# Self-attention on one core: output projection by row tiles, value product in three fp32r passes behind the scores

**Profiler page.** One profiled execution on the slowest core, in us unless ns is written; L12 is line 12 of the kernel. 1 busy time (PEld: TensorE's weight loads), 2 busy tenths in 40 slices (PEclk: granted clock), 3 DMA queues, 4 the chain that ended last, 5 costly groups with the idle time before them and its releaser, 6 DMA issues.

```text
span 498.6 us, 10127 instructions
## 1 busy us (share of the span) xinstructions
PE 477.9 (96%) x4160; PEld 359.6 (72%) x4160; DVE 357.0 (72%) x760; ACT 218.0 (44%) x336; POOL 197.6 (40%) x190
## 2 busy tenths in 40 slices
PE   8699999999989999999999999999999999988996
PEld 3476767777767887777787778778777776654554
DVE  4877787775687974468885646987556876769995
ACT  4666565643553222233332333231333224356896
POOL 4333445260000699998324000140300052317896
PEclk9999999999999999999999999999999999998999
DMA  4725243420330011111000000000000000000112
GB/s 117 213 36 142 62 104 70 127 83 1 128 105 3 21 44 43 42 43 33 1 2 0 2 1 0 1 1 1 0 1 2 1 1 0 1 0 24 42 36 72
DMA packets 21341, 20.08 MB, mean 40 GB/s; under 512 B 9136, under 2 KB 17200, under 8 KB 21296
## 3 DMA queue, kind: packets, MB, share of 16 engines
q1 hardware_dynamic: 20832, 18.98, 13.7%
q10 hardware_dynamic: 464, 0.46, 0.3%
HBM read 15.76 MB, written 2.10 MB: 36 GB/s over the span
## 4 chain that ended last, share of the span: by engine, by line
PE 84%; DVE 9%; issue 2%; ACT 2%; POOL 1%; DMA 1%; ACTq 0%; POOLq 0%; DVEq 0%
PE psum L1217 17%; PE psum L1219 15%; PE psum L1218 15%; PE psum L392 8%; PE psum L1465 7%; PE psum L1575 7%; PE psum L1509 4%; PE psum L1305 3%; PE psum L1283 3%; PE psum L1373 2%; DVE hid L1073 2%; ACT pT_sb L646 1%; PE psum L1541 1%; PE psum L389 1%; DVE rowf L1078 1%
## 5 line engine op out<-in xcount | busy, mean ns | idle before, releaser
L1134 DVE TENSOR_REDUCE small<-psum 128x8 f32<-128x512 f32 x32 | 22.1, 690 | 65.2 <-PE psum L1575 65.1
L711 ACT CAST oT_hi<-psum 128x512 fp32r<-128x512 f32 x64 | 34.4, 589 | 67.8 <-PE psum L1465 67.6
L486 POOL TENSOR_TENSOR rstd<-veps,power 128x4 f32<-128x4 f32 (+1 forms) x11 | 13.8, 1253 | 115.7 <-DVE mv L864 115.7
L1217 PE MATMUL psum<-oT_hi,wo_hi 128*128 128x512 f32 x128 | 55.7, 435 | 0.0
L1217 PE MATMUL psum<-hT_hi,wq_hi 128*128 128x512 f32 x128 | 51.3, 400 | 0.1
L1219 PE MATMUL psum<-oT_lo,wo_hi 128*128 128x512 f32 x128 | 50.9, 397 | 0.0
L916 DVE TENSOR_TENSOR qT_sb<-psum,cosq 128x512 f32<-128x512 f32 x64 | 43.8, 684 | 9.7 <-PE psum L1219 9.5
L1218 PE MATMUL psum<-oT_hi,wo_lo 128*128 128x512 f32 x128 | 50.6, 396 | 0.0
L816 ACT COPY pT_sb<-psum 128x512 f32<-128x512 f32 x32 | 18.8, 588 | 72.2 <-PE psum L392 72.2
L1219 PE MATMUL psum<-hT_lo,wq_hi 128*128 128x512 f32 x128 | 50.1, 391 | 0.0
L1218 PE MATMUL psum<-hT_hi,wq_lo 128*128 128x512 f32 x128 | 50.0, 391 | 0.0
(11 more groups left out here) (154 smaller groups left out, 1073.8 us busy)
## 6 DMA issues: line engine op xcount, KB each, us to landing
stage<-a_wq SPq DMA_DIRECT2D x8, 256.0 KB, 3.5
stage<-a_wo SPq DMA_DIRECT2D x8, 256.0 KB, 3.3
wgv<-f_wgvT SPq DMA_DIRECT2D x4, 512.0 KB, 3.8
stage<-f_wgvT SPq DMA_DIRECT2D x8, 256.0 KB, 2.6
out<-xres SPq DMA_DIRECT2D x16, 128.0 KB, 1.7
xres<-x SPq DMA_DIRECT2D x3, 512.0 KB, 4.6
kbd<-kraw SPq DMA_DIRECT2D x48, 32.0 KB, 2.1
wdown<-f_woutT SPq DMA_DIRECT2D x4, 256.0 KB, 4.2
```

Of the source, the lines that this page charges most:

```text
L711: nc.scalar.copy(o_rows(oT_hi, g, s, e), bank(4 + e).rearrange("p (t h q) -> p t h q", t=2, h=GH)).then_inc(p2_oh, 1)
L1134: nc.vector.tensor_reduce(small[:, 4, 0:CB], ps, AX.X, ALU.max).then_inc(p2_mx, 1)
L1217: nc.tensor.matmul(dst, w_hi, m_hi, start=k == 0, stop=False)
```

**Timings so far.**

| what | value |
|---|---|
| time, median of 3 (range) | 499.29 us (498.83 to 499.52) |
| profiled execution: its own time, its span | 500.36 us, 498.6 us |
| TensorE busy | 477.9 us, 96% of the span |
| VectorE / ScalarE / GpSimd busy | 357.0 / 218.0 / 197.6 us |
| chain that ended last | TensorE 84%, VectorE 9% |
| granted TensorE clock, mean | 0.997 |
| value product, 256 matmuls | 36.3 us busy, mean 402 ns |
| low part of its result, VectorE, 64 times | 43.2 us, mean 680 ns |
| high part of its result, ScalarE, 64 times | 34.4 us, mean 589 ns |

**Reference program.**

```python
q = (x @ Wq)  # 16 heads of 128;   k, v = x @ Wk, x @ Wv  # 4 heads of 128
q = q * cq + rotate_half(q) * cq
k = k * ck + rotate_half(k) * ck
k, v = repeat(k, 4, axis=1), repeat(v, 4, axis=1)
attn = softmax(einsum('bhnd,bhmd->bhnm', q, k) * 128 ** -0.5)
out = einsum('bhnm,bhmd->bhnd', attn, v)
x = x + out.transpose(0, 2, 1, 3).reshape(b, n, H * HD) @ Wo
```

**Modification.** The value product is done in three fp32r passes: v and the transposed probabilities are split into a high part (ScalarE, on the way out of PSUM) and a low part (VectorE, PSUM minus high part). From the second pair of a chunk on it comes after the scores. The output projection now has rows of o as the stationary operand and 256 columns of Wo as the moving one, so y comes out by row tiles and is added to the residual by halves; the copy and the eight transposes of y are gone. A group's projection is spread over two pairs, a row tile before and one after the transposes of each. oT_hi and oT_lo hold one group instead of two. The scores, the other projections and the MLP stay.

```diff
 # ScalarE
             def v_front(c, j):
-                nc.scalar.copy(v_sb[:, j, :], bank(j % 2)).then_inc(p2_ve, 1)
+                nc.scalar.copy(v_hi[:, j, :], bank(j % 2)).then_inc(p2_vh, 1)
...
-                    if i == 3 and not first:
-                        evacuate_yT(c - 1)
...
-                    nc.scalar.copy(pT2[:, i // 2 % 2, :, (i % 2) * P:(i % 2 + 1) * P],
+                    nc.scalar.copy(pT2_hi[:, i // 2 % 2, :, (i % 2) * P:(i % 2 + 1) * P],
 # VectorE
+            def v_low(c, j):
+                dve.wait_ge(p2_vh, c * CT + j + 1)
+                nc.vector.tensor_tensor(v_lo[:, j, :], bank(j % 2), f32(v_hi[:, j, :]),
+                                        ALU.subtract).then_inc(p2_ve, 1)
+            def probs_low(c, i):
+                dve.wait_ge(p2_ph, c * PAIRS + i + 1)
+                ns = slice((i % 2) * P, (i % 2 + 1) * P)
+                nc.vector.tensor_tensor(pT2_lo[:, i // 2 % 2, :, ns], bank(2).rearrange("p (t n) -> p t n", t=CT),
+                                        f32(pT2_hi[:, i // 2 % 2, :, ns]), ALU.subtract).then_inc(p2_pe, 1)
-            def update_residual(c):
-                dve.wait_ge(p2_yt, c + 1)
-                for j in range(CT):
+            def update_residual(c, half):
+                dve.wait_ge(p2_y, 2 * c + half + 1)
+                for j in (2 * half, 2 * half + 1):
 # TensorE, weight_v
-                    for e in range(2):
-                        rows = slice(e * SQ, (e + 1) * SQ)
-                        last = nc.tensor.matmul(psum[:, 4 + e, (t % 2) * 2 * P:(t % 2 + 1) * 2 * P],
-                                                v_sb[rows, t, g * AD:(g + 1) * AD], pT2[rows, g % 2, t, :],
-                                                start=True, stop=True, skip_group_check=True)
+                    for k, (v, p) in enumerate(((v_hi, pT2_hi), (v_lo, pT2_hi), (v_hi, pT2_lo))):
+                        for e in range(2):
+                            rows = slice(e * SQ, (e + 1) * SQ)
+                            last = nc.tensor.matmul(psum[:, 4 + e, (t % 2) * 2 * P:(t % 2 + 1) * 2 * P],
+                                                    v[rows, t, g * AD:(g + 1) * AD], p[rows, g % 2, t, :],
+                                                    start=k == 0, stop=k == 2, skip_group_check=True)
-            def project_o(c, h):
-                g = h // GH
-                pe.wait_ge(p2_ol, (c * AG + g) * CT + CT)
-                for m in range(KD):
-                    ms = slice(m * P, (m + 1) * P)
-                    last = three_passes(bank(6 + m), wo_hi[:, h, ms], wo_lo[:, h, ms],
-                                        oT_hi[:, g % 2, h % GH, :], oT_lo[:, g % 2, h % GH, :], h, AH)
+            def project_o(c, g, t):
+                s, cs = t // 2, slice(t % 2 * P, (t % 2 + 1) * P)
+                y = psum[:, 6 + s, t % 2 * D:(t % 2 + 1) * D]
+                pe.wait_ge(p2_ol, (c * AG + g) * CT + 2 * s + 2)
+                if g == 0 and t % 2 == 0 and c >= 1:
+                    pe.wait_ge(p2_x, (c - 1) * CT + 2 * s + 2)
+                for h in range(GH):
+                    a = GH * g + h
+                    nc.tensor.matmul(y, oT_hi[:, s, h, cs], wo_hi[:, a, :], start=a == 0 and t % 2 == 0, stop=False,
+                                     skip_group_check=True)
+                    nc.tensor.matmul(y, oT_hi[:, s, h, cs], wo_lo[:, a, :], start=False, stop=False,
+                                     skip_group_check=True)
+                    last = nc.tensor.matmul(y, oT_lo[:, s, h, cs], wo_hi[:, a, :], start=False, stop=a == AH - 1,
+                                            skip_group_check=True)
-            def transpose_y(c):
-                pe.wait_ge(p2_ye, c + 1)
...
 # TensorE, phase_2, pair i
-                    for b, g, s in attended(c, i, first):
-                        weight_v(b, g, s)
+                    if i == 0:
+                        for b, g, s in attended(c, i, first):
+                            weight_v(b, g, s)
                     (scores of the pair)
+                    if i >= 1:
+                        for b, g, s in attended(c, i, first):
+                            weight_v(b, g, s)
...
-                    for b, h in early:
-                        project_o(b, h)
+                    if unit:
+                        project_o(unit[0], unit[1], 2 * unit[2])
                     (projections of the next heads, transposes of the probabilities)
-                    if i == 3 and not first:
-                        transpose_y(c - 1)
...
-                        for b, h in late:
-                            project_o(b, h)
+                    if unit and (i < PAIRS - 1 or more):
+                        project_o(unit[0], unit[1], 2 * unit[2] + 1)
```

More of the change, by code:

```diff
@@ L118, in build @@
         sc_sb = sb("sc_sb", [P, 2, 1024])
-        pT_sb = sb("pT_sb", [P, 2, 1024])
         qT_sb = sb("qT_sb", [P, 1024])
@@ L145, in build @@
             xoT = sb1("xoT", [P, KD, P])
+            pT_sb = sb1("pT_sb", [P, 2, 1024])
         with ExitStack() as p2:
@@ L150, in build @@
             kT = sb2("kT", [P, AG, CR])
-            v_sb = sb2("v_sb", [P, CT, AG * AD])
-            oT_hi = sb2("oT_hi", [P, 2, GH, CR], F32R)
-            oT_lo = sb2("oT_lo", [P, 2, GH, CR], F32R)
+            v_hi = sb2("v_hi", [P, CT, AG * AD], F32R)
+            v_lo = sb2("v_lo", [P, CT, AG * AD], F32R)
+            oT_hi = sb2("oT_hi", [P, 2, GH, 2 * P], F32R)
+            oT_lo = sb2("oT_lo", [P, 2, GH, 2 * P], F32R)
             norm_w = sb2("norm_w", [P, D])
@@ L159, in build @@
             ys = sb2("ys", [P, 2, D])
+            pT_hi = sb2("pT_hi", [P, 2, 1024], F32R)
+            pT_lo = sb2("pT_lo", [P, 2, 1024], F32R)
         with ExitStack() as p3:
@@ L246, in build @@
         p2_ke = sem("p2_k_in_sbuf")
+        p2_vh = sem("p2_v_hi_ready")
         p2_ve = sem("p2_v_in_sbuf")
@@ L256, in build @@
         p2_pT = sem("p2_probs_transposed")
+        p2_ph = sem("p2_probsT_hi_ready")
         p2_pe = sem("p2_probsT_in_sbuf")
@@ L260, in build @@
         p2_ol = sem("p2_oT_lo_ready")
-        p2_y = sem("p2_yT_ready")
-        p2_ye = sem("p2_yT_in_sbuf")
-        p2_yt = sem("p2_y_ready")
+        p2_y = sem("p2_y_halves_ready")
         p2_x = sem("p2_residual_updated")
@@ L292, in build @@
         s2_sb = sc_sb[:, 0, CR:2 * CR]
-        yT_sb = sc_sb[:, 1, :].rearrange("p (c r) -> p c r", c=KD)
-        pT2 = pT_sb[:, :, :].rearrange("p g (t n) -> p g t n", t=CT)
+        pT2_hi, pT2_lo = (t[:, :, :].rearrange("p g (t n) -> p g t n", t=CT) for t in (pT_hi, pT_lo))
         u_sb = sc_sb[:, 0, 0:2 * D].rearrange("p (i d) -> p i d", i=2)
@@ L324, in attended, with o_rows @@
             return [(c, i // 2 - 1, i % 2)]
-        def o_rows(t, g, s, e):
-            rows = t[:, g % 2, :, :].rearrange("p h (s t e q) -> p s e t h q", s=2, t=2, e=2)
-            return rows[:, s, e, :, :, :]
+        def o_rows(t, s, e):
+            return t[:, s, :, :].rearrange("p h (t e q) -> p e t h q", t=2, e=2)[:, e, :, :, :]
         def projected(c, i, first):
[L333 to L337, removed]
+            if i < 3:
+                return None if first else (c - 1, AG - 2 + (i + 1) // 2, (i + 1) % 2)
+            return c, (i - 3) // 2, (i - 3) % 2
         def centred_at(d):
@@ L706, in v_front @@
                 act.wait_ge(p2_v, c * CT + j + 1)
-                nc.scalar.copy(v_sb[:, j, :], bank(j % 2)).then_inc(p2_ve, 1)
+                nc.scalar.copy(v_hi[:, j, :], bank(j % 2)).then_inc(p2_vh, 1)
             def evacuate_o(c, g, s, e):
                 act.wait_ge(p2_o, (c * AG + g) * 2 + s + 1)
-                nc.scalar.copy(o_rows(oT_hi, g, s, e),
+                nc.scalar.copy(o_rows(oT_hi, s, e),
                                bank(4 + e).rearrange("p (t h q) -> p t h q", t=2, h=GH)).then_inc(p2_oh, 1)
@@ L717, in sum_slices @@
                     nc.scalar.activation(w, w, ACT.Abs, accum_out=wabs[:, i, c:c + 1]).then_inc(s_abs, 1)
-            def evacuate_yT(c):
-                act.wait_ge(p2_y, c + 1)
-                nc.scalar.copy(yT_sb[:, :, :], bank(6, 2)).then_inc(p2_ye, 1)
             def round_unit(d):
@@ L815, in phase_2 @@
                     act.wait_ge(p2_pT, c * PAIRS + i + 1)
-                    nc.scalar.copy(pT2[:, i // 2 % 2, :, (i % 2) * P:(i % 2 + 1) * P],
+                    nc.scalar.copy(pT2_hi[:, i // 2 % 2, :, (i % 2) * P:(i % 2 + 1) * P],
                                    bank(2).rearrange("p (t n) -> p t n", t=CT)
-                                   ).then_inc(p2_pe, 1)
+                                   ).then_inc(p2_ph, 1)
                     if i < 2:
@@ L831, in _ @@
                 evacuate_o(CHUNKS - 1, AG - 1, j // 2, j % 2)
-            phase_3([-1, 0, 1])
-            evacuate_yT(CHUNKS - 1)
-            phase_3(range(2, TILES + 2))
+            phase_3(range(-1, TILES + 2))
         @block.vector
@@ L1013, in o_low @@
```

(93 more changed lines are left out.)

**Outcome.** New time over old: 0.9957, so close to no change.

The changed kernel took 497.41 us (median of 8 runs, 496.58 to 498.34), beside 499.42 us of the kernel before on the same chip (8 runs): a ratio of 0.9957, 95% interval 0.9945 to 0.9969.

A forecast was written before the change was run, and what follows sets the result against it. The prediction took TensorE as the bound in mid-attention, busy all 70 us. It summed 499.3 + 12 (value product) + 1 (narrow matmuls) - 3.5 (transposes) - 2.5 (tail) = 506.3 us, predicting 506, range 499 to 519.

The forecast's parts named there:

- The value product, +12 us: Value product on TensorE: 8 fp32 matmuls become 24 fp32r, 1.06 to 1.44 us, 0.38 more in each of 32.
- The price per pair: Value product on TensorE: an fp32r pair of 256 columns costs 0.12 us, so 12 pairs take 1.44 us.
- the overlap of two by rows: Value product on TensorE: two matmuls sharing the array by rows still overlap; 24 matmuls count as 12 pairs.
- Low parts on VectorE, no stall: VectorE in attention: twelve subtractions of about 0.68 us a chunk, 8 us on 46, fit.
- The exponential behind the product, no stall: Attention: exponential comes about 1.2 us later, but TensorE has product, projection and two query heads meanwhile; no stall counted.
- The transposes of y (3.5 us): Output projection: eight transposes of y go, 0.88 us in each of four chunks, saving 3.5 us.
- the tail (2.5 us): Tail, where VectorE is busier: of 2.99 us VectorE idle before the residual update, 2.5 us is taken back.
- 1 us for narrow matmuls: Output projection: two matmuls of 256 columns for one of 512, within a few ns; 1 us added.
- strongest way to the other side: Value product: 24 narrow matmuls overlap so well it costs no more; only savings stay, about 493.5 us; faster 0.14.

**Why the prediction was wrong.**

**The main cause.** The kernel became 2.1 us faster (ratio 0.9957, 0.9945 to 0.9969), and not some 7 us slower, because the value product in three fp32r passes is cheaper than the one in fp32, not dearer: 0.90 us for 1.06. Over 32 products that is some 5.3 us gained; the low parts lose 4.7 us of it again in one stretch of the first chunk. What is left of the gain is mostly the output projection by row tiles, about 2.7 us, less about 1.3 us for the later place of the product. With the old projection and an fp32 product behind the scores the ratio was 1.0027 (1.0012 to 1.0043); with the row tiles added 0.9972 (0.9955 to 0.9989); with the fp32r product on top 0.9957; with 2 us of row statistics moved out of the stalled first pair 0.9897 (0.9873 to 0.9921). The step of the row tiles and that of the statistics are clear of the intervals. The step of the fp32r product is not; its two halves are read from the traces.

**The value product, +12 us: wrong, and the step that sank the forecast.** The prediction took the profile's "x8" for 8 fp32 matmuls and let the change make 24 of them. The code issues 4, and each fp32 matmul leaves two records (128 issued, 256 counted); fp32r matmuls leave one (384 issued, 384 counted). So 4 became 12: six pairs, each starting 0.12 us after the one before, 0.90 us with the ends, against 1.06. The price per pair that the prediction took, 0.12 us, was right, and so was the overlap of two by rows; a count was doubled. (The ends add 0.18 us, which the prediction left out.) The fp32 pair costs 0.53 us, over four fp32r passes and not two. The Trainium skill ("TensorE: Matmul & The Clock Gate", Part 3: Packing small matmuls, The mechanism) says that matmuls in different row groups run together; the trace agrees, with two records in each 0.12 us. With the product put back to fp32 and the low parts left out the middle two chunks took 2.67 us more, 0.17 for each product.

**Low parts on VectorE, no stall: right in the steady state, wrong in the first chunk.** The prediction held 8 us more a chunk to fit beside 46 of 70. From 250 to 320 us TensorE indeed stayed 100% busy. But at the start of attention VectorE waited 2.04 us for the high part of v, in a gap that it had filled with row statistics. TensorE idled 0.81 and 2.12 us, and in the traced execution then had a clock of 0.53 for 3.5 us, which cost about 1.0 us. That part was chance: in the kernel with the product ahead of the scores TensorE idled 2.10 us at the same place and the clock stayed at 1.00. Without the low parts (product in fp32) the stretch from the second scores to the third took 7.41 us for 12.08, and the first chunk was 3.95 us shorter; with only the statistics moved the first chunk was 3.13 us shorter, and the kernel took 495.58 us. An average of busy time over the middle says nothing of the first pairs, where VectorE has other work and TensorE has no output projection to do meanwhile.

**The exponential behind the product, no stall: right but for the first chunk.** The prediction counted on an output projection that TensorE has to do meanwhile; the first pairs of the first chunk have none. The old kernel with only the product moved behind the scores was 0.27% slower (0.12 to 0.43), lost mainly in that chunk, 1.6 us there. In its third pair what came late was not the exponential but the next queries: their projection stood behind the product, VectorE waited 1.22 us for it where it had waited 0.16, and TensorE then waited 0.97 us for VectorE.

**The transposes of y (3.5 us) and the tail (2.5 us), less 1 us for narrow matmuls: right in direction, too large.** Together they were to give 5.0 us; with an fp32 product in the same place the row tiles gave about 2.7 us. In the middle chunks they gained only 0.30 us each where the transposes cost 0.88. The projection's two narrow matmuls for one wide take a little more: 12 in 1.44 us against 6 in 1.41, by estimate some 0.5 us in a chunk of 16 such tiles, 2 us in all where 1 us was put down. In the tail from the last scores they gained 4.97 us, of which 2.8 is work that moved forward: 2.2 us is its own, where the forecast had 3.4 (the 2.5 and one of four times 0.88). From the kernel before to the changed one that tail fell by 5.35 us, which is no clean measure: a product of 0.90 us came into it, and the mean clock there was 0.98 before and 1.00 after (the same code, in the kernel with the statistics moved, took 79.49 us at 0.98 instead of 78.67).

With these terms the sum reads 499.4 - 5.3 + 4.7 + 1.3 - 2.7 = 497.4 us, as measured. That it closes so well is luck, as the last two terms are uncertain by about 1 us each.

The prediction's strongest way to the other side, a product that costs no more than today, named the right direction but not the reason: it put it down to overlap, and it had no stall in it.

**What to carry to other kernels.**

Before a cost per matmul is read from a profile, set its count against the loops of the code: fp32 matmuls were counted twice here, and a doubled count turned a gain of 5 us in the product into a loss of 12. When an engine gets more work, look at the first pass through a pipeline by itself: which gap does the new work fill, what stood in that gap, and does anything behind it hold a buffer that the bound engine needs. A part that measures near zero may be two large effects that cancel. Here most of the loss went with a move of one line: with the row statistics three pairs later the ratio to the kernel before fell from 0.9957 to 0.9897.

**What the runs showed of the hardware.**

An fp32 matmul of 64 rows and 256 columns took 0.53 us for two side by side, an fp32r one 0.12 us (0.22 for the first pair of a row of them). For this shape three fp32r passes are therefore cheaper than one fp32 matmul, even in rows of six pairs (0.90 against 1.06 us for two row tiles). A TensorE idle time of 2.12 us at 130 us was followed by a mean granted clock of 0.53 over 3.5 us; with that idle time removed the clock of the same stage was 1.00. In the kernel with the product ahead of the scores an idle time of 2.10 us at the same place was followed by a clock of 1.00 over 3.5 us, so an idle time of this length can bring the lower clock but need not.
